# An attention and quantised-FFN tower on one core: biases and mean removal folded into the projection weights, with a new order of scores, GpSimd work and final rounding

**Profiler page.** The page is one execution under the profiler, slowest core; times in us unless marked ns, Lnnn a source line. Parts: engine busy times, 40 slices in busy tenths (PEclk is TensorE's granted clock), DMA queues, the critical chain, the costliest instruction groups (busy, mean ns, idle before and its releaser), DMA issues. The chain is left out here.

```text
span 101.0 us, 2064 instructions
## 1 busy us (share of the span) xinstructions
PE 91.2 (90%) x676; PEld 81.4 (81%) x676; DVE 82.4 (82%) x299; ACT 63.6 (63%) x148; POOL 45.2 (45%) x59
## 2 busy tenths in 40 slices
PE   5963997999999999999999999999999999947870
PEld 2541696999999999999999999999899986546650
DVE  4599468669789969987996999579999988799950
ACT  3504689694883978597397859968836325535530
POOL 1085437436169438916953891890717043000000
PEclk9999999999999999999999999999999999999998
DMA  2950023050050014005101100300000000003485
GB/s 61 317 161 0 0 57 92 10 148 1 0 123 27 0 47 112 0 0 120 36 3 37 38 0 0 75 6 0 3 0 0 6 0 3 0 0 104 129 230 134
DMA packets 6492, 5.25 MB, mean 52 GB/s; under 512 B 849, under 2 KB 6353, under 8 KB 6482
## 3 DMA queue, kind: packets, MB, share of 16 engines
q1 hardware_dynamic: 6064, 4.93, 18.4%
q10 hardware_dynamic: 418, 0.20, 0.7%
HBM read 2.30 MB, written 1.51 MB: 38 GB/s over the span
## 5 line engine op out<-in xcount | busy, mean ns | idle before, releaser
L707 POOL TENSOR_TENSOR pcos<-base,con 128x368 f32<-128x368 f32 x8 | 7.8, 973 | 17.5 <-ACT base L565 17.5
L475 PE MATMUL bank<-kern,vv 92*128 92x92 f32 x128 | 15.6, 275 | 0.0
L475 PEld LDWEIGHTS bank<-kern,vv 92*128 92x128 f32 x128 | 14.9, 192 | 0.4 <-issue 0.2
L565 ACT ACTIVATE uT<-bank,col 128x368 f32<-128x368 f32 x16 | 8.2, 563 | 8.4 <-PE bank L316 8.4
L725 POOL TENSOR_TENSOR rr<-powin,expo 128x3 f32<-128x3 f32 x8 | 7.2, 902 | 10.0 <-DVE powin L881 9.9
L621 ACT ACTIVATE xn<-bank,nmrx,rxg 128x128 f32<-128x128 f32 x24 | 9.2, 458 | 3.6 <-DVE nmrx L942 3.6
L504 PE MATMUL bank<-wo,prod 128*128 128x128 f32 x84 | 10.5, 275 | 0.0
L504 PEld LDWEIGHTS bank<-wo,prod 128*128 128x128 f32 x84 | 10.3, 191 | 0.0
L836 DVE SCALAR_TENSOR_TENSOR prod<-bank,uT 128x368 f32<-128x368 f32 x16 | 8.4, 532 | 1.8 <-PE bank L475 1.8
L732 POOL TENSOR_SCALAR yn<-h,rr,nmr 128x128 f32<-128x128 f32 x18 | 9.3, 531 | 1.1 <-DVE nmr L886 0.6
L745 POOL TENSOR_TENSOR rr<-powin,expo 128x6 f32<-128x6 f32 x7 | 9.2, 1319 | 1.2 <-DVE powin L966 1.2
(11 more groups left out here) (122 smaller groups left out, 235.9 us busy)
## 6 DMA issues: line engine op xcount, KB each, us to landing
xT<-patches SPq DMA_DIRECT2D x8, 184.0 KB, 2.6
bswp<-base SPq DMA_DIRECT2D x14, 92.0 KB, 2.1
out<-h SPq DMA_DIRECT2D x7, 128.0 KB, 1.9
wuv<-uv_t SPq DMA_DIRECT2D x1, 320.0 KB, 3.1
out<-h SPq DMA_DIRECT2D x1, 224.0 KB, 2.6
out<-h SPq DMA_DIRECT2D x2, 112.0 KB, 2.3
con<-consts SPq DMA_DIRECT2D x1, 156.0 KB, 3.6
wo<-o_t SPq DMA_DIRECT2D x1, 128.0 KB, 3.3
```

What stands on the lines that cost most here:

```text
L475: last = mm(per_batch(kv_ps[c], b), vv[g.par][:, b, c * 128:(c + 1) * 128], per_batch(kern[g.par], b), start=True, stop=True)
L565: run(to, src, ACT.Silu, **kw).then_inc(silu_done, 1)
```

**Timings so far.**

| | us |
|---|---|
| median of 3 runs | 103.47 (103.0 to 104.37) |
| the profiled execution's own time | 102.75 |
| its span in the profile | 101.0 |
| TensorE matmul (PE) busy | 91.2 |
| VectorE (DVE) busy | 82.4 |
| ScalarE (ACT) busy | 63.6 |
| GpSimd (POOL) busy | 45.2 |
| PE busy from 20 to 75 us | 54.99 of 55 |
| PE busy from 85 to 101 us | 10.38 of 16 |

**Reference program.**

```
h    = patches @ W + b                        # 32 x 92 x 128
x    = layernorm(h)
xn   = x / max(norm(x) / sqrt(128), 1e-5) * ln_g
act  = silu(xn @ uv_w.T + uv_b)               # 640 wide: u 256, v 256, base 128
q, k = rope(base * gamma + beta)              # two gammas, two betas
kern = square(relu((q k^T + w_bias[t - s]) / sqrt(128)))
a    = (u * (kern @ v)) @ o_w.T + o_b
h2   = h + x + a
y    = layernorm(h2)
out  = h2 + fp8(y * 448/max|y|) @ fp8(weight * 448/max|weight|) * scales   # fp8 e4m3, rounded in fp32
```

**Change tried.**

- The projection weights are centred on the chip: TensorE multiplies them by ln_g * (I - 1/128), and adds the bias divided by 128 in every row. From group one on the transposed activations get 1.0 added, so that the product holds the bias; ScalarE's SiLU has no bias there and the matmul of the bias row of v is left out. Group zero still uses the raw weights and its own biases. The ln_g gain on VectorE goes for those groups.
- In steps other than 0 the scores stand ahead of the token product on TensorE.
- GpSimd forms y from the mean and the power, without VectorE's offset, and does so before the sine product.
- The guard of the second norm is one maximum instead of two operations.
- In the tail ScalarE makes |y| scaled and y scaled for the two middle pairs of groups, and VectorE does two operations on a pair instead of three.
- Nine of the 17 matmuls on zeros at the start are left out.

```diff
 R_B, R_OB, R_VB, NROW = 0, D, 2 * D, 2 * D + E
...
+        UV_PART = ((2 * E, 2 * E + D), (E, 2 * E), (0, E))
+
+        def centred_ps(i):
+
+            return (ring[1], kv_ps[0], so_ps)[i][:, 0:UV_PART[i][1] - UV_PART[i][0]]
+
+        def weights(g):
+
+            return (rawh, rawl) if g.first() else (wuvh, wuvl)
...
+            def centre(i):
+
+                lo, hi = UV_PART[i]
+                mm(centred_ps(i), centring[:, :], wuv[:, lo:hi], start=True, stop=False)
+                mm(centred_ps(i), unit[:, :], uvb[:, lo:hi], start=False, stop=True).then_inc(centred, 1)
...
-                    if g.c == 0:
-                        pe.wait_ge(wuvl_ready, 1)
+                    if g.first():
+                        pe.wait_ge(rawl_ready, 1)
+                    else:
+                        pe.wait_ge(wuvl_ready, 3)
...
+                if k.n != 0 and not k.last():
+                    scores(k)
...
-                if not k.last():
+                if k.n == 0:
                     scores(k)
...
-                        mm(ps[0:S, :].rearrange("p (b e) -> p b e", b=2), ones2[:, 0:S],
-                           row2[:, R_VB:R_VB + E].unsqueeze(1).to_broadcast([128, 2, E]), start=True, stop=False)
+                        if g.first():
+                            mm(ps[0:S, :].rearrange("p (b e) -> p b e", b=2), ones2[:, 0:S],
+                               row2[:, R_VB:R_VB + E].unsqueeze(1).to_broadcast([128, 2, E]), start=True, stop=False)
...
-                            last = split_product(ps[0:S, b2 * E:(b2 + 1) * E], x, (wuvh[:, E:2 * E], wuvl[:, E:2 * E]),
-                                                 False, b2 == 1)
+                            last = split_product(ps[0:S, b2 * E:(b2 + 1) * E], x, [part[:, E:2 * E] for part in weights(g)],
+                                                 b2 == 0 and not g.first(), b2 == 1)
...
                         keep_clock(kv_ps[1], FILL[1])
+                        pe.wait_ge(uv_in, 16)
+                        pe.wait_ge(uvb_in, 16)
+                        pe.wait_ge(unit_ready, 1)
+                        pe.wait_ge(centring_ready, 1)
+                        centre(0)
+                        centre(1)
...
                     if g.c == 0:
+                        centre(2)
                         keep_clock(kv_ps[1], FILL[2])
...
+            act.wait_ge(uvb_zero, 1)
+            act.dma_start(uvb[0:1, :], uv_b).then_inc(uvb_in, 16)
...
-            run(wuvh[:, :], wuv[:, :], ACT.Copy).then_inc(wuvh_ready, 1)
+            run(rawh[:, :], wuv[:, :], ACT.Copy).then_inc(rawh_ready, 1)
...
+            def high_weights(i):
+                lo, hi = UV_PART[i]
+                act.wait_ge(centred, i + 1)
+                run(wuvh[:, lo:hi], centred_ps(i), ACT.Copy).then_inc(wuvh_ready, 1)
...
+            def own_bias(g, c):
+
+                return {"bias": col[:, c:c + 1]} if g.first() else {}
...
+                    gain, offset = (rxg, nmrx) if g.first() else (rr1[g.par][:, NT:], nm1[g.par][:, NT:])
                     for j in range(NT):
                         last = run(xn[g.par][:, j, :], h_ps[g.par][:, j * D:(j + 1) * D], ACT.Identity,
-                                   scale=rxg[:, j:j + 1], bias=nmrx[:, j:j + 1])
+                                   scale=gain[:, j:j + 1], bias=offset[:, j:j + 1])
...
+                    if g.first():
+                        high_weights(0)
+                        high_weights(1)
                     wait(act, xt_ready, g.n + 1)
-                    run(xnTh[g.par][:, :], tr_ps[:, 0:T], ACT.Copy).then_inc(xnT_ready, 1)
+                    run(xnTh[g.par][:, :], tr_ps[:, 0:T], ACT.Identity,
+                        bias=0.0 if g.first() else 1.0).then_inc(xnT_ready, 1)
...
-                        silu(g, 3 + c, uT[g.par][:, c, :], ring[(g.c + 3 + c) % 2][:, 0:T],
-                             bias=col[:, C_BU0 + c:C_BU0 + c + 1])
-                if k.n < G - 1:
+                        silu(g, 3 + c, uT[g.par][:, c, :], ring[(g.c + 3 + c) % 2][:, 0:T], **own_bias(g, C_BU0 + c))
+                if k.n in (2, 3):
                     magnitudes(k + -2)
...
+                if k.n == -2:
+                    high_weights(2)
...
-            for n in range(G - 3, G - 1):
-                magnitudes(Group(0, n))
+            magnitudes(Group(0, G - 2))
+            magnitudes(Group(0, G - 1))
+
+            def magnitude_and_scaled(q):
+
+                y = yT[:, q * 2 * T:(q + 1) * 2 * T]
+                act.wait_ge(yT_ready, 2 * q + 2)
+                act.wait_ge(scales_ready, 2)
+                run(coarse[q][:, :], y, ACT.Abs, scale=xmag[:, 7:8]).then_inc(split_coarse, 1)
+                run(scaled[q][:, :], y, ACT.Copy, scale=xmag[:, 2:3]).then_inc(scaled_ready, 1)
+
+            magnitude_and_scaled(1)
             act.wait_ge(gain_out, 1)
             act.wait_ge(wq_ready, 1)
             run(wout[:, :], wq[:, :], ACT.Copy, scale=xmag[:, 4:5]).then_inc(wout_ready, 1)
-            magnitudes(Group(0, G - 1))
+            magnitude_and_scaled(2)
...
-            pool.wait_ge(wuvh_ready, 1)
-            nc.gpsimd.tensor_tensor(wuvl[:, :], wuv[:, :], wuvh[:, :].bitcast(F32), ALU.subtract).then_inc(wuvl_ready, 1)
+            nc.gpsimd.memset(uvb[:, :], 0.0).then_inc(uvb_zero, 1)
+            nc.gpsimd.memset(unit[:, :], 0.0).then_inc(unit_zero, 1)
+            pool.wait_ge(unit_zero, 1)
+            nc.gpsimd.memset(unit[0:1, :], 1.0 / D).then_inc(unit_ready, 1)
+
+            pool.wait_ge(rawh_ready, 1)
+            nc.gpsimd.tensor_tensor(rawl[:, :], wuv[:, :], rawh[:, :].bitcast(F32), ALU.subtract).then_inc(rawl_ready, 1)
             pool.wait_ge(con_in, 16)
+            pool.wait_ge(col_in, 16)
+            nc.gpsimd.tensor_scalar(centring[:, :], ident, -1.0 / D, col[:, C_LNG:C_LNG + 1],
+                                    ALU.add, ALU.mult).then_inc(centring_ready, 1)
...
-                    wait_apart(pool, offset2_ready, g.n + 1, con_in, 16)
+                    wait(pool, mean2, g.n + 1)
+                    wait(pool, pow2_ready, g.n + 1)
+                    wait(pool, amax_ready, g.n - 1)
+                    wait(pool, yt_ready, g.n - 1)
...
-                                                       rr2[g.par][:, j:j + 1], nmr2[g.par][:, j:j + 1], ALU.mult, ALU.add)
+                                                       mv2[g.par][:, j, 0:1], rr2[g.par][:, j:j + 1], ALU.subtract, ALU.mult)
...
-                    second_powers(k + -1)
-                    sines(k + 1)
+                second_powers(k + -1)
                 if k.there() and not k.last():
                     second_output(k + -1)
+                if not (k + 1).last():
+                    sines(k + 1)
...
+            def low_weights(i):
+                lo, hi = UV_PART[i]
+                dve.wait_ge(wuvh_ready, i + 1)
+                v.tensor_tensor(wuvl[:, lo:hi], centred_ps(i), wuvh[:, lo:hi].bitcast(F32),
+                                ALU.subtract).then_inc(wuvl_ready, 1)
...
             def residual_gain(g):
-                v.tensor_scalar(ra1[g.par][:, :], rr1[g.par][:, 0:NT], 1.0, None, ALU.add)
-                v.scalar_tensor_tensor(nmra[g.par][:, :], mv1[g.par][:, :, 0], -1.0, rr1[g.par][:, 0:NT], ALU.mult, ALU.mult).then_inc(resid_ready, 1)
+
+                v.tensor_scalar(ra1[g.par][:, :], rr1[g.par][:, 0:NT], 1.0, None, ALU.add).then_inc(resid_ready, 1)
+
+            def offsets(g, parts):
+
+                both = [ap[:, 0:parts * NT].rearrange("p (k j) -> p k j", k=parts) for ap in (nm1[g.par], rr1[g.par])]
+                mean = mv1[g.par][:, :, 0].unsqueeze(1).to_broadcast([128, parts, NT])
+                return v.scalar_tensor_tensor(both[0], mean, -1.0, both[1], ALU.mult, ALU.mult)
...
-                    v.tensor_scalar(rxg[:, :], rr1[g.par][:, NT:], col[:, C_LNG:C_LNG + 1], None, ALU.mult).then_inc(gain_ready, 1)
-                    if g.c > 0:
-                        residual_gain(g)
-                    wait(dve, gain_ready, g.n + 1)
-                    v.scalar_tensor_tensor(nmrx[:, :], mv1[g.par][:, :, 0], -1.0, rxg[:, :], ALU.mult, ALU.mult).then_inc(scale_ready, 1)
+                if g.first():
+                    dve.wait_ge(col_in, 16)
+                    dve.wait_ge(pow0_ready, 1)
+                    v.tensor_scalar(rxg[:, :], rr1[0][:, NT:], col[:, C_LNG:C_LNG + 1], None, ALU.mult).then_inc(gain_ready, 1)
+                    dve.wait_ge(gain_ready, 1)
+                    v.scalar_tensor_tensor(nmrx[:, :], mv1[0][:, :, 0], -1.0, rxg[:, :], ALU.mult, ALU.mult).then_inc(scale_ready, 1)
+                elif g.there():
+                    wait(dve, pow1_ready, g.n + 1)
+                    offsets(g, 2).then_inc(scale_ready, 1)
+                    residual_gain(g)
...
-                    v.tensor_scalar(guard[:, :], mv1[g.par][:, :, 1], EPS * EPS, EPS * EPS * EPS,
-                                    ALU.mult, ALU.add).then_inc(guard1, 1)
```

(94 more changed lines are left out.)

21 lines of the change are left out of this document (11 added, 10 removed).

**Predicted.** TensorE's issue was taken to bound the steps from 20 to 75 us, and a VectorE chain the tail after 87 us. The terms, 3.2 - 0.5 - 0.4 + 0.6 = 2.9 us less, gave 100.6 us, range 99.0 to 102.6.

**Effect.** Change in run time: -1.1%.

The changed kernel takes 101.88 us (median of 4, 101.74 to 102.2) against 103.23 us (median of 4) for the kernel before: a ratio of 0.9892, 95% interval 0.9856 to 0.9928. So it is faster, by 1.1 us (0.7 to 1.5), where 2.9 us were forecast. The ratio compares fast runs alone: without one run of 104.37 us the kernel before has a median of 103.0 us here, as in the later series (102.98 and 103.0). The two lines that follow are the span and the busy times of the page of the changed kernel (profiled execution 102.2 us).

What follows compares the result with a forecast made beforehand.

Steps and rivals of the forecast that it cites:

- the smaller of the forecast's two gains, the tail: VectorE's tail: two pairs lose a 0.40 us operation, 0.7 us less, 0.1 us given back for a second scale.
- the loop, which was to give 2.7 us: Loop: 3.2 us from the left-out bias matmuls of v, less 0.5 us for the scores' wait.
- I take 0.45 us for each of seven groups: 3.2 us off the path: v products on TensorE: leaving out the bias row, issued twice per group, saves 0.45 us for each of seven groups.
- a step costs what TensorE issues in it: Loop, 20 to 75 us: TensorE is busy without a gap, so its issued work sets a step's length.
- the scores start the rest of the step earlier: Steps with scores ahead of the token product: the rest of the step starts earlier; no separate gain was given.
- The scores' wait for the join: Scores ahead must wait for the previous group's join, 0.1 us or so in about five steps: 0.5 us back.
- The start: GpSimd's centring matrix before its first power, and the centred weights' split before the first base product: 0.4 us more.
- The strongest way to the other side: Dependent weights delay everything by 2 us; scores' join wait and later sine product keep the step's length: 104.5 us.

**Why the forecast had the direction right and the size wrong.**

**The main cause of the measured outcome is the tail.** The change makes the kernel 1.1 us faster, and its new tail alone is worth 0.9 of them: with the old tail put back the kernel took 102.87 us, a ratio of 0.9984 to the kernel before. All else in the change, loop, start and GpSimd, nets to 0.2 us (in the traces the last maximum of |y| begins at 85.21 us instead of 85.47). Behind that VectorE takes 11.43 us from the last maximum to its last copy, where it took 12.38. So the direction came out right by the smaller of the forecast's two gains, the tail; the loop, which was to give 2.7 us, would hardly have shown by itself.

**The step that failed: "I take 0.45 us for each of seven groups: 3.2 us off the path".** It took every bias matmul of v that is left out at its issue time, since TensorE is busy without a gap from 20 to 75 us and "a step costs what TensorE issues in it". The issue time was right: the v products and their bias took 1.93 us before and take 1.44 after, 0.49 less. But a busy engine says only that nothing else is slower, not by how much. In step 3 of the kernel before (timeline; scores, square, transposes, kernel times v):

```profile
45.01 0.81 PE L346 MATMUL bank<-qT,kT 128*92 128x92 f32 x8
...
47.04 0.51 ACT L579 ACTIVATE kern<-positive 92x368 f32<-92x368 f32 x1
...
47.53 0.49 PE L460 MATMUL bank<-con,xn 128*128 128x128 f32 x3
...
47.86 1.92 PE L475 MATMUL bank<-kern,vv 92*128 92x92 f32 x16
```

The square ends at 47.55 us and kernel times v begins at 47.86, 0.31 us later; where TensorE really waits for the square it begins 0.14 us later (48.70 to 48.84, with the scores put back behind). So the chain from the scores over sum, relu and square had 0.17 us of slack beside a TensorE without a gap, and by these rows no more of the 0.49 us could be gained at this place. With the scores behind the token product, leaving out the bias matmuls was measured at 0.5 us in all (ratios to the kernel before of 1.0024 with them and 0.9978 without), and a step then takes 8.77 us instead of 8.86, 0.09 less. The reading "the scores start the rest of the step earlier" was in the forecast, but not that most of the gain hangs on it.

**Where the expected 3.2 us went.** The left-out matmuls and the move of the scores were to give 2.7 us together, and with both put back the kernel took 103.29 us, 1.4 us more: so they are worth half of that. The scores ahead of the token product give the chain 0.9 us more in steps 1 to 4, and only there. In steps 0, 5 and 6 no token product stands between, TensorE waits 0.55, 0.30 and 0.46 us for the square, and the gain is gone: with six of the fourteen bias matmuls put back in just these steps the kernel took 101.75 us, no more than without them. In step 0 some 0.4 us of the wait come from VectorE, which begins the sum with the bias 1.34 us after the scores' start (18.91 to 20.25) where it took 0.92 before (18.64 to 19.56); what holds it, the profile does not show. In step 1 the scores begin 0.54 us after the last matmul of the base product (26.74 to 27.28), as they wait for the join (VectorE's addition of the output product to the residual); in step 3 it is 0.22. Nothing is gained in step 1; steps 2 to 4 gain 0.3 us each. From the second group's token product to the last kernel times v that is 0.83 us (+0.27 to -0.56), where 2.7 were forecast. The rest of the change takes back what is left: with both put back the last maximum begins 0.84 us later than in the kernel before (86.31 and 85.47), by the start, steps 0 and 5 and the end of the loop; the forecast had 0.4 us for the start and nothing for the others.

**The scores' wait for the join** was forecast at 0.1 us in five steps, 0.5 us. It is 0.2 us a step in the trace: from the start of the base product to the next matmul it takes 0.64 us (43.71 to 44.35) instead of 0.59 (43.53 to 44.12), and the scores, whose first weights are loaded only then, take 0.73 instead of 0.59. That is twice the size; but what the forecast had wrong here is the sign of the move, a cost of 0.5 us: with the scores put back behind the token product the kernel took 102.84 us, 0.9 us more by the ratios (0.9978 and 0.9892). The move is what makes the left-out matmuls worth more than 0.5 us, and the left-out matmuls are what makes the move bearable: scores ahead with the bias matmuls in place took 105.94 us, 3.1 us more than the kernel before (ratio 1.0305). Why that is so much is read from its trace and not tested: VectorE's rotation of k runs into GpSimd's sine product, takes 1.34 us instead of 0.59, and makes the join late.

**The start** was forecast at 0.4 us and costs 0.27 in this pair of profiles (token product of group two, 12.23 to 12.50). Most of that is the clock: TensorE's granted clock is at its full level (2.4 GHz) from 4.46 us on in the kernel before and from 9.33 us on in the changed one, and in a run with the same start and that level from 4.54 us on the token product begins at 12.32, 0.09 later than before. The first power on GpSimd kept its time, 7.05 us, as VectorE's shorter guard paid for what stands ahead of it.

**The tail** was forecast at 0.6 us and is worth 0.95: the first of three operations a pair is worth its distance to the next (0.44 us) and not the 0.35 taken, the sum is 0.05 us shorter in its new form, and the second scale costs 0.07 and not 0.1: two pairs take 3.66 us instead of 4.67. That the forecast of the whole is not off by more is owed in part to this term, which errs the other way than the loop.

**Not foreseen: 0.30 us lost at the end of the loop** (-0.56 at the last kernel times v, -0.26 at the last maximum). With GpSimd's operation and order as before, 0.2 us of it came back in the trace; GpSimd's y takes 0.80 us a tile in its new form, 0.53 in the old one. In the loop that is off the path: the same run was as long as the changed kernel (101.68 us).

**The strongest way to the other side** was a long start and a step that stays as long as it was by the join and the later sine product. The step is 8.55 us where it was 8.88; the join cost 0.2 us of it, and the sine product did not show (with GpSimd's order and operation put back the kernel took 101.68 us). With the bias matmuls put back and the scores ahead a step took 9.65 us, with both in play.

**What to carry to other kernels.**

Before pricing work that leaves a fully busy engine, look for the next limit at the same place: how long before its use was each operand ready? Here the square had ended 0.31 us ahead of the matmul that reads it, 0.14 of that its latency, and so 0.49 us less work was worth 0.17 at most; 0.09 a step was measured. Two edits that each act on another chain of one loop are measured together and apart, since here one was worth 0.5 or 4.2 us as the other stood. A tail that is a bare chain on one engine gives back what is taken out of it, and can be priced from its rows.

**What the runs showed of the hardware.**

GpSimd's tensor-by-scalars operation on 128 x 128 values took 798 ns on average (median 797) as subtract and multiply, and 540 ns (median 448) as multiply and add on the same tiles and the same per-row operands, so neither the strided mean nor the tile makes the length. The order of GpSimd's work was put back in the same run, but the last group's tile that stands alone differs as much: 801 ns at 82.1 us, 448 ns at 81.7 us. The Trainium skill (Perfetto Trace Analysis, Per-instruction lifecycle) says that GpSimd's spans in a profile are not to be trusted and that the spacing of starts is the better measure; by that measure the two forms differ as well, with 2.32 us from the first of three tiles to the next operation in the changed kernel (47.40 to 49.72) and 1.56 us with multiply and add (48.56 to 50.12).

VectorE's rotation of k (two tiles in SBUF, 128 x 368) took 0.59 us by itself and 1.33 to 1.38 us in the four steps where it began at the start of GpSimd's sine product, in the run with the bias matmuls put back. The Trainium skill (SBUF — State Buffer, SBUF: two separate sides) states that the two engines share a pair of ports as an exclusive lock for a VectorE operation with two SBUF inputs against a GpSimd operation that reads SBUF, and that the one that comes second is blocked entirely. The sine product agrees with that to a good part: in all eleven cases in which the rotation began with a sine product or inside one, over seven profiles, it ended 0.39 to 0.41 us behind the end of the sine product, whether it had begun at its start (52.05 to 53.39, the sine product 52.02 to 52.99) or 0.44 us into it (24.54 to 25.47, the sine product 24.10 to 25.07). The y tiles do not: in the changed kernel the same rotation runs beside them (49.31, y from 47.40 to 49.76) and takes 0.59 us, and in the kernel before, beside the multiply-and-add form, 0.70. Nor does the rotation block a sine product that comes second: that of 49.72 us, begun inside the rotation, took 1.03 us, where the others in that kernel take 0.97 to 0.99.
